# Row maxima of four heads and four token tiles turned by one product of 16 columns

## What was changed

`mx` changes from (tile, head) to (head, tile) order in its free dimension, so that its 16 columns lie in the order of the rows that leave. One product with all 16 columns as weights replaces four products with four columns each; its result is 16 rows of 128 in place of 4 rows of 512. The copy and `mrow` take that shape, and the transfer writes 16 rows of 128 into the same 2 x 2 x 512 elements of `QS`. The maxima write their results to the new places. Decoder and cross-attention are changed alike.

```diff
--- before.py
+++ after.py
@@ -188,7 +188,7 @@
 def send_maximum(sp, mrow, QS, c, done):
 
 
-    sp.dma_start(QS[R_MAX:P:P // 2, 2 * c:2 * c + 2, :], mrow[c % 2][0:C, :]).then_inc(done.sem, 16)
+    sp.dma_start(QS[R_MAX:P:P // 2, 2 * c:2 * c + 2, :], mrow[c % 2][:, :]).then_inc(done.sem, 16)
 
 
 class CrossStart:
@@ -702,9 +702,8 @@
         def turn_maxima(kind, body_n, n, c):
             bank = free_tile(pe, kind, body_n, "MT", c)
             pe.wait_ge(mx_in.sem, mx_in.after(n, ST * (c + 1)))
-            for t in range(TT):
-                last = pe.matmul(bank[0:C, t * P:(t + 1) * P], mx[c % 2][:, t, :], ident16[:, :], start=True, stop=True)
-            last.then_inc(MT_ps.sem, 1)
+            pe.matmul(bank[0:C * TT, 0:P], mx[c % 2].rearrange("p h t -> p (h t)"), ident16[:, :], start=True, stop=True)\
+              .then_inc(MT_ps.sem, 1)
 
         def attend(n, c):
 
@@ -967,7 +966,7 @@
         def max_row(kind, n, c):
             act.wait_ge(MT_ps.sem, MT_ps.after(n, c + 1))
             act.wait_ge(m_in[c % 2].sem, m_in[c % 2].after(n, c // 2))
-            act.activation(mrow[c % 2][0:C, :], tile(kind, "MT", c)[0:C, :], ACT.Copy).then_inc(mrow_in.sem, 1)
+            act.activation(mrow[c % 2][:, :], tile(kind, "MT", c)[0:C * TT, 0:P], ACT.Copy).then_inc(mrow_in.sem, 1)
 
         def gelu_high(kind, n, m):
             act.wait_ge(H_ps.sem, H_ps.after(n - 1, m + 1))
@@ -1196,9 +1195,9 @@
             if s == 0:
                 dve.wait_ge(MT_ps.sem, MT_ps.after(n, c - 1))
             if s < 2:
-                out, src = mx[c % 2][:, 2 * s + 1, :], M[:, :].rearrange("p (h k) -> p h k", h=C)
+                out, src = mx[c % 2][:, :, 2 * s + 1], M[:, :].rearrange("p (h k) -> p h k", h=C)
             else:
-                out = mx[c % 2][:, 0:TT:2, :].rearrange("p b h -> p h b")
+                out = mx[c % 2][:, :, 0:TT:2]
                 src = M[:, :].rearrange("p (h b k) -> p h b k", h=C, b=GB)
             dve.tensor_reduce(out, src, AX.X, ALU.max, negate=True).then_inc(mx_in.sem, 1)
 
@@ -1606,11 +1605,8 @@
         def turn_maxima(n, c):
             bank = free_tile(pe, "MT", n, c)
             pe.wait_ge(mx_in.sem, mx_in.after(n, CH * (c + 1)))
-            turned = mx[c % 2].rearrange("p t h -> p (t h)").rearrange("p (b h q) -> p b q h", b=GB, q=2)
-            for t in range(TT):
-                last = pe.matmul(bank[0:C, t * P:(t + 1) * P], turned[:, t // 2, t % 2, :], ident16[:, :],
-                                 start=True, stop=True)
-            last.then_inc(MT_ps.sem, 1)
+            pe.matmul(bank[0:C * TT, 0:P], mx[c % 2].rearrange("p h t -> p (h t)"), ident16[:, :], start=True, stop=True)\
+              .then_inc(MT_ps.sem, 1)
 
         def key_scores(n, c, b):
 
@@ -1823,7 +1819,7 @@
         def max_row(n, c):
             act.wait_ge(MT_ps.sem, MT_ps.after(n, c + 1))
             act.wait_ge(m_in[c % 2].sem, m_in[c % 2].after(n, c // 2))
-            act.activation(mrow[c % 2][0:C, :], work("MT", n, c)[0:C, :], ACT.Copy).then_inc(mrow_in.sem, 1)
+            act.activation(mrow[c % 2][:, :], work("MT", n, c)[0:C * TT, 0:P], ACT.Copy).then_inc(mrow_in.sem, 1)
 
         def exps(n, c, b):
             if b == 0:
@@ -2005,8 +2001,8 @@
             dve.wait_ge(M_ps.sem, M_ps.after(n, CH * c + b + 1))
             if b == 0:
                 dve.wait_ge(MT_ps.sem, MT_ps.after(n, c - 1))
-            dve.tensor_reduce(mx[c % 2][:, 2 * b:2 * b + 2, :],
-                              M.rearrange("p (r x) -> p r x", r=2)[:, :, 0:CS].rearrange("p r (h k) -> p r h k", h=4),
+            dve.tensor_reduce(mx[c % 2].rearrange("p (r i) t -> p r i t", r=2)[:, :, :, 2 * b:2 * b + 2],
+                              M.rearrange("p (r x) -> p r x", r=2)[:, :, 0:CS].rearrange("p r (i q k) -> p r i q k", i=2, q=2),
                               AX.X, ALU.max, negate=True).then_inc(mx_in.sem, 1)
 
         def outputs(n, t):
@@ -2868,8 +2864,8 @@
 
             shared["QK"] = [sa(f"QK{h}", [P, 4, GT], F16) for h in range(2)]
             shared["qk32"] = sa("qk32", [P, 2, GT], F32)
-            shared["mx"] = [sa(f"mx{i}", [P, TT, C], F16) for i in range(2)]
-            shared["mrow"] = [sa(f"mrow{i}", [C, GT], F16) for i in range(2)]
+            shared["mx"] = [sa(f"mx{i}", [P, C, TT], F16) for i in range(2)]
+            shared["mrow"] = [sa(f"mrow{i}", [C * TT, P], F16) for i in range(2)]
             shared["OTs"] = sa("OTs", [P, C, GT], F32)
             shared["On"] = sa("On", [P, TT, D], F32)
             shared["oT"] = [sa(f"oT{h}", [P, KD, GT], F16) for h in range(2)]
```

## The computation

```python
# in each of the 4 self-attention layers
xn = layer_norm(x, ln1_w[i], ln1_b[i])
scores = jnp.einsum('bhqd,bhkd->bhqk', q, k) / math.sqrt(HD)
scores = scores + mask[None]                       # causal mask and ALiBi
attn = jax.nn.softmax(scores, axis=-1)
x = x + out_projection(jnp.einsum('bhqk,bhkd->bhqd', attn, v))
xn = layer_norm(x, ln2_w[i], ln2_b[i])
x = x + gelu(xn @ ffn1_w[i].T + ffn1_b[i]) @ ffn2_w[i].T + ffn2_b[i]
...
x = _layernorm(x + attn_stack(x))
x = _layernorm(x + cross_attention(x, ctx_768))    # the same softmax, over 120 keys
x = _layernorm(x + experts(x))                     # 8 experts, top 2
```

## Baseline

| | before |
|---|---|
| time, median of 3 runs | 3519.01 us (3516.69 to 3519.39) |
| span of the profiled execution | 3516.1 us, 90238 instructions |
| TensorE busy (PE) | 3323.8 us, 95% |
| VectorE busy (DVE) | 2613.4 us, 74% |
| ScalarE busy (ACT) | 2351.5 us, 67% |
| GpSimd busy (POOL) | 1416.6 us, 40% |
| mean DMA rate | 35 GB/s |

### One profiled run, no edit

One profiled execution on the slowest core, in us unless ns is written; L12 is line 12 of the kernel. 1 busy time (PEld: TensorE's weight loads), 2 busy tenths in 40 slices (PEclk: granted clock), 3 DMA queues, 4 the chain that ended last, 5 costly groups with the idle time before them and its releaser, 6 DMA issues. The chain is left out here.

```text
span 3516.1 us, 90238 instructions
## 1 busy us (share of the span) xinstructions
PE 3323.8 (95%) x36704; PEld 2322.3 (66%) x36704; DVE 2613.4 (74%) x5238; ACT 2351.5 (67%) x3540; POOL 1416.6 (40%) x1308
## 2 busy tenths in 40 slices
PE   5899999999999999999987888799999999999998
PEld 3677676777767767677764555466666666666665
DVE  4766666676676666666666888898888888888877
ACT  4777777777777777777754766566666566666665
POOL 1233232323323232332334543564444444445475
PEclk8999999999999999999998999899999999999999
DMA  3100111111110011100111112100000000000001
GB/s 122 42 29 29 41 48 39 35 33 41 41 46 32 27 38 53 46 29 29 35 43 54 58 62 71 64 13 26 13 14 27 1 26 1 27 1 27 1 13 37
DMA packets 103052, 124.56 MB, mean 35 GB/s; under 512 B 17680, under 2 KB 90640, under 8 KB 100496
## 3 DMA queue, kind: packets, MB, share of 16 engines
q1 hardware_dynamic: 102640, 118.78, 10.3%
HBM read 50.13 MB, written 8.39 MB: 17 GB/s over the span
## 5 line engine op out<-in xcount | busy, mean ns | idle before, releaser
L2818 POOL TENSOR_TENSOR e_hT<-e_h,e_hT 128x512 f16<-128x512 f32 x512 | 613.2, 1200 | 604.7 <-ACT e_hT L2567 581.2
L2561 ACT ACTIVATE e_h<-e_h,e_b 128x512 f32<-128x512 f32 x512 | 365.4, 714 | 418.0 <-DVE e_h L2647 418.0
L1203 DVE TENSOR_REDUCE mx<-maxima_pair 128x4 f16<-128x1024 f32 (+1 forms) x384 | 470.3, 1225 | 234.4 <-PE maxima_pair L681 231.8
L93 PE MATMUL bank<-xT,w_half 128*128 128x512 f16 x2400 | 561.1, 384 | 5.6 <-DVE xT L1146 3.9
L992 ACT ACTIVATE PR<-scores_pair 128x1024 f32<-128x1024 f32 x384 | 392.3, 1022 | 127.9 <-PE scores_pair L698 119.5
L1331 POOL TENSOR_TENSOR QK<-qk,QK 128x512 f16<-128x512 f32 x128 | 148.0, 1156 | 629.9 <-ACT qk L921 433.9
L93 PEld LDWEIGHTS bank<-xT,w_half 128*128 128x128 f16 x2400 | 226.1, 99 | 260.4 <-issue 17.3
L2505 PE MATMUL bank<-VS,e_hT 128*128 128x256 f16 x3072 | 390.0, 274 | 6.2 <-DVE VS L2610 4.8
L2505 PE MATMUL bank<-e_w,e_hT 128*128 128x256 f16 x3072 | 388.7, 273 | 4.5 <-POOL e_hT L2818 4.3
L2505 PEld LDWEIGHTS bank<-VS,e_hT 128*128 128x128 f16 x3072 | 300.8, 98 | 113.2 <-DVE VS L2610 5.3
L2505 PEld LDWEIGHTS bank<-e_w,e_hT 128*128 128x128 f16 x3072 | 300.7, 98 | 109.8 <-POOL e_hT L2818 6.5
(11 more groups left out here) (219 smaller groups left out, 6980.4 us busy)
## 6 DMA issues: line engine op xcount, KB each, us to landing
QS<-QK SPq DMA_DIRECT2D x240, 128.0 KB, 2.1
KS<-QK SPq DMA_DIRECT2D x192, 128.0 KB, 2.1
PR<-in_expert_weights SPq DMA_DIRECT2D x16, 1024.0 KB, 4.9
stage<-in_weights SPq DMA_DIRECT2D x48, 256.0 KB, 3.6
xT<-in_x SPq DMA_DIRECT2D x8, 512.0 KB, 4.1
xT_f<-xT SPq DMA_DIRECT2D x8, 512.0 KB, 3.7
stage<-xT_f SPq DMA_DIRECT2D x4, 1024.0 KB, 5.3
out<-stage SPq DMA_DIRECT2D x8, 512.0 KB, 3.9
```

Source lines behind the costliest of these rows:

```text
L93: last = pe.matmul(out, stat(a, k), mov(b, k), start=(k == 0 and n == 0), stop=(k == tiles - 1 and n == 2))
L1203: dve.tensor_reduce(out, src, AX.X, ALU.max, negate=True).then_inc(mx_in.sem, 1)
L2561: act.activation(h32[r % 2][:, j, :], h32[r % 2][:, j, :], ACT.Gelu, bias=b1[:, e, m:m + 1], scale=1.0 / WS)\
L2818: pool.tensor_tensor(hT[r % 2][1][:, f, part], h32[r % 2][:, j, :], hT[r % 2][0][:, f, part], ALU.subtract)\
```

## A guess before measuring

TensorE was taken to bound the decoder; 20.5 us there plus about 3 us of the cross-attention's 5.1 us made 23.5 us, with perhaps 1 to 3 us from ScalarE's copy: 3,495 us, range 3,485 to 3,509 us.

## On the chip

About level: a run takes 0.29% less time than it did.

The changed kernel takes 3508.38 us (median of 10 runs, 3504.34 to 3510.82) against 3519.2 us before (10 runs, 3515.16 to 3523.55). The ratio is 0.9971 with a 95% interval of 0.9963 to 0.9979: 10.8 us faster, where 24 us were forecast.

The account below looks back on a forecast made before the run.

Parts of the forecast that it names:

- A turning product costs 0.054 us, a turn gives back 0.16 us: Every turn: four products span 0.38 us, one 0.219 us, so each further one costs TensorE 0.054 us; a turn saves 0.16 us.
- 128 x 0.16 = 20.5 us in the decoder, where TensorE hardly waits: Decoder: 128 turns save 0.16 us each, 20.5 us, all counted because TensorE is busy 672.04 of 680.00 us.
- The full granted clock: Decoder, 1,100 to 1,780 us: TensorE was read as busy 672.04 of 680.00 us at the full granted clock.
- About 3 us from the cross-attention: Cross-attention: 32 turns save 5.1 us, about 3 us counted, since some turns start only when VectorE's maxima arrive.
- 1 to 3 us from the shorter copy: Cross-attention: ScalarE's copy shrinks from 4x512 to 16x128, freeing the bank earlier; credited with perhaps 1 to 3 us.
- VectorE's cost and the transfer unchanged: Maxima reduce the same 1,024 elements at the same cost; the transfer moves the same bytes, a little delay staying hidden.
- The shorter rows, the strongest way to a slower kernel: Rows land later, exposed every turn: 0.55 us for 160 transfers, 88 us, about 3,583 us; slower by over 0.2%: chance 0.04.

## Looking back

### Why the prediction was right in direction and too large in size

Forecast were 3,495 us, 20.5 us off the decoder, about 3 us off the cross-attention, and a range to 3,509 us; measured were 3508.38 us, just inside the range, but not for a reason that the prediction gave. The kernel is faster because TensorE, which sets the pace of the decoder, has three products fewer at each turn of the row maxima. It is 10.8 us and not 24 us faster because the decoder kept 7.0 us of 20.5 us: a wait for VectorE took 0.24 us of the 0.65 us in every group of 512 tokens, and more and longer falls of TensorE's clock took about 6.7 us. The cross-attention gave 0.3 us, and 2.7 us in the experts are luck.

- *A turning product costs 0.054 us, a turn gives back 0.16 us.* Right. In a steady group all that follows a turn starts 0.16 us earlier at each of the four, and when VectorE was given 0.62 us of slack beside two of them (one of its subtractions, a low part of the hidden layer, moved later), the group fell from 54.64 to 54.00 us. The Trainium skill, in "TensorE: Matmul & The Clock Gate", section "Back-to-back issue gap", gives about 81 ns for each product of 128 columns in a stream with weight loads; by that a turn would have given back an estimated 0.24 us. The trace differs with 54 ns, and the measurement decides.
- *"128 x 0.16 = 20.5 us in the decoder, where TensorE hardly waits", all of it counted.* This is the step that failed. TensorE hardly waited because VectorE was just in time. The turns of the attention outputs reuse a PSUM bank that VectorE must first have read; in the group looked at, that read ended at 711.32 us, and TensorE's loads, begun at 711.03 us, ran through without a wait. Two turns lie ahead of that meeting and behind the point where VectorE's work starts, so TensorE came 0.33 us earlier, VectorE did not, and 0.25 us of waiting appeared. A group kept 0.41 us; over 32 groups this is 13.1 us in place of 20.5. The busy share that was read, 672.04 of 680 us, and VectorE's 67% in the same stretch say nothing on this: VectorE is a limit for 11 us of each 54.6 us, and hardly idle in them. The kernel before with the same low part moved stayed at 54.64 us a group and 3519.24 us, so the wait is one that the change made.
- *The full granted clock was taken as given.* Not so. At the changes of layer TensorE pauses 2 to 3.5 us for VectorE; some of these pauses are followed by a fall of the granted clock to half, the 1.2 GHz level. Six windows of 24 us around them hold 16.8 us of it before and 30.2 us after, an estimated loss of 6.7 us. With VectorE's splitting of the next layer's weights put later on both sides, which shortens the pauses alike and leaves each kernel one such fall, the change is worth 13.7 us in the decoder and not 7.0 us. The Trainium skill, in "TensorE: Matmul & The Clock Gate", section "What's actually happening", says that the clock is gated by how busy TensorE has been; the trace agrees in that each of these falls (to 0.50) comes with such a pause or behind it.
- *About 3 us from the cross-attention, plus 1 to 3 us from the shorter copy.* Too much: 0.3 us came. The stretch from the decoder's last copy to that of the cross-attention took 373.0 us before and 372.7 us after, and it hardly differed with the low part moved on both sides (376.6 and 376.3 us) or the splitting later on both (372.8 us twice). TensorE's turns wait 11.6 us there for the maxima before and 11.7 us after, and VectorE is busy 227 of 270 us. That VectorE is the limit is argued from these rows, and the clock is a rival to it: read in steps of 10 us, 1,890 to 2,160 us before hold 51 us at half clock, and the same part of the changed kernel, 1,883 to 2,153 us, holds 58 us, a loss of up to 3.5 us by estimate. No run took the two apart.
- *VectorE's cost and the transfer unchanged.* Right: the maxima take 1225 and 1227 ns, the issue 550 ns, and key scores waited for the transfer once, 0.6 us. The shorter rows, the strongest way to a slower kernel, cost nothing that shows.
- *Nothing was forecast for the experts.* They took 2.7 us less in the profiled execution, 1349.6 us against 1352.3 us, and that is luck. With the change and the moved low part they took 1352.2 us by the same instructions, so it isn't a saving of the change. It goes with one fall of the clock behind a pause of 1.9 us: the four profiled executions with that fall, the kernel before among them, took 1352.0 to 1352.3 us, and the two without it, the changed kernel with and without the later splitting, 1349.4 and 1349.6 us. Why the clock falls there or not was not tried.

### What to carry to other kernels

An engine that is busy 99% of a stretch can still be in step with another that is busy 67%: before all of a saving is counted, ask of each wait that the busy engine passes just in time by how much, and whether what ends it also starts after the saved work. Here the slack was about 0.1 us against 0.33 us saved, and moving 0.62 us of the other engine's work past the meeting point was what let the saving through. Pauses at rare points, such as a change of layer, can cost a fall of the clock on top of their own length (3.4 to 6.8 us at half clock here), so compare the granted clock around each before trusting a sum.

### What the runs showed of the hardware that was not expected

The same pause can be followed by a fall of the clock or not. Windows over a pause at the second change of layer, before and after; TensorE's busy time is the first after the length, the clock third from the right:

```profile
1032.00:1034.20 2.20, 0.00 (x0) 0.00 (x0) 2.17 (x3) 2.17 (x4) 0.00 (x0) 1.00 0.36 121
1034.20:1037.60 3.40, 3.37 (x36) 1.70 (x38) 1.23 (x1) 2.98 (x6) 2.40 (x3) 1.00 0.00 0
```

```profile
1026.20:1028.40 2.20, 0.00 (x0) 0.00 (x0) 2.15 (x3) 2.17 (x4) 0.00 (x0) 1.00 0.20 68
...
1028.90:1033.20 4.30, 4.30 (x14) 1.45 (x12) 1.23 (x1) 2.35 (x4) 3.15 (x3) 0.60 0.00 0
```

TensorE does the same work on both sides of the same 2.2 us in both kernels; one stays at full clock, the other falls behind it. It is no accident of one execution: the mean granted clock of the whole kernel was 0.975 to 0.977 in 13 runs of the kernel before and 0.971 to 0.973 in 10 of the changed one. What decides between the two was not tried.

A transfer of the same 4 KB as 16 rows of 256 bytes showed no cost over 4 rows of 1024 bytes: 550 ns of issue in both, and no new waits.
